# Turned gate/up product in a mixture of experts: weights stand, tokens stream

### What is the reference?

```python
E, K, CAP, H, I = 64, 6, 128, 512, 192
gx = xp[buf_tok]                                   # (E, CAP, H): up to 128 token rows for each expert
gu = jnp.einsum('ech,ehi->eci', gx, gate_up_proj)  # (E, CAP, 2 * I)
g, u = jnp.split(gu, 2, axis=-1)
hid = jax.nn.silu(g) * u                           # (E, CAP, I)
eo = jnp.einsum('eci,eih->ech', hid, down_proj) * buf_w[..., None]
routed = jnp.zeros((T + 1, h), x.dtype).at[buf_tok.reshape(-1)].add(eo.reshape(-1, h))[:T]
```

### What does the change do?

The gate/up product exchanges its operands: blocks of 128 weight columns stand, and the 128 turned tokens stream. There are three blocks by four chunks, and the product comes out with hidden columns in the partitions. The hidden turns and their copies go, with `hid`, `hT_done` and `hidT_ready`. VectorE's multiplication writes `hidT` directly, in three pieces of 64 partitions, since gate and up columns share the middle block. The silu takes 256 columns instead of 192. The transposes of expert e + 1 and their copy now stand ahead of the gate/up product of expert e instead of behind it.

```diff
-        eg = sb("eg", [P, I])
-        hid = sb("hid", [P, 2, 2 * I])
+        eg = sb("eg", [P, 2 * P])
...
-                def hid_turn(e):
-
-                    pe.wait_ge(hid_ready, e + 1)
-                    for i, c in enumerate((1, 2) if e % 2 else (0,)):
-                        last = nc.tensor.transpose(GU[e % 2][:, i * P:(i + 1) * P], hid[:, e // 2 % 2, c * P:(c + 1) * P], k.ident[:])
-                    last.then_inc(hT_done, 1)
+                def gate_up(e):
+
+                    pe.wait_ge(gu_in[e % U], 16 * (e // U + 1))
+                    pe.wait_ge(gxT_ready, e + 1)
+                    if e >= 2:
+                        pe.wait_ge(hid_ready, e - 1)
+                    for m in range(2 * I // P):
+                        for c in range(KC):
+                            last = nc.tensor.matmul(GU[e % 2][:, m * P:(m + 1) * P], gu_w[:, e % U, c, m * P:(m + 1) * P],
+                                                    gxT[:, e % 2, c, :], start=(c == 0), stop=(c == KC - 1))
+                    last.then_inc(gu_done, 1)
...
                 for e in range(E):
-                    pe.wait_ge(gu_in[e % U], 16 * (e // U + 1))
-                    pe.wait_ge(gxT_ready, e + 1)
-                    if e >= 2:
-                        pe.wait_ge(hidT_ready, e - 1)
-                    for c in range(KC):
-                        last = nc.tensor.matmul(GU[e % 2][:, 0:2 * I], gxT[:, e % 2, c, :], gu_w[:, e % U, c, :],
-                                                start=(c == 0), stop=(c == KC - 1))
-                    last.then_inc(gu_done, 1)
                     if e + 1 < E:
                         transposes(e + 1)
-                    if e:
-                        hid_turn(e - 1)
+                    gate_up(e)
                     for u in range(first_unit(e), first_unit(e + 1)):
                         unit(u)
                     if e >= 2:
                         (down_rest if e % 2 else down_first)(e // 2 - 1)
-                hid_turn(E - 1)
...
                 for e in range(E):
+                    if e + 1 < E:
+                        gx_copy(e + 1)
                     act.wait_ge(gu_done, e + 1)
                     if e:
                         act.wait_ge(hid_ready, e)
-                    nc.scalar.activation(eg[:], GU[e % 2][:, 0:I], ACT.Silu).then_inc(eg_ready, 1)
-                    if e + 1 < E:
-                        gx_copy(e + 1)
+                    nc.scalar.activation(eg[:], GU[e % 2][:, 0:2 * P], ACT.Silu).then_inc(eg_ready, 1)
...
+                def place_of(n):
+
+                    return n // 2, slice(n % 2 * REST, (n % 2 + 1) * REST)
+
                 def hidden(e):
 
                     v, q = e % 2, e // 2
                     dve.wait_ge(eg_ready, e + 1)
-                    if v == 0 and q >= 2:
-                        dve.wait_ge(hT_done, e - 2)
-                    nc.vector.tensor_tensor(hid[:, q % 2, v * I:(v + 1) * I], GU[v][:, I:2 * I], eg[:], ALU.mult).then_inc(hid_ready, 1)
-
-                def hidden_turned(e):
-
-                    v, q = e % 2, e // 2
-                    dve.wait_ge(hT_done, e + 1)
-                    nc.vector.tensor_copy(hidT[:, q % 2, v:1 + 2 * v, :].rearrange("p c q -> p (c q)"),
-                                          GU[v][:, 0:(1 + v) * P]).then_inc(hidT_ready, 1)
+                    if q >= 2:
+                        dve.wait_ge(dn_done, 2 * (q - 1))
+                    for i in range(3):
+                        g, u, h = place_of(i), place_of(3 + i), place_of(3 * v + i)
+                        last = nc.vector.tensor_tensor(hidT[h[1], q % 2, h[0], :], GU[v][u[1], u[0] * P:(u[0] + 1) * P],
+                                                       eg[g[1], g[0] * P:(g[0] + 1) * P], ALU.mult)
+                    last.then_inc(hid_ready, 1)
```

More of the change, by code:

```diff
@@ L242, in main_block @@
         g_in = [sem(f"eg_in{u}") for u in range(GX)]
-        gT_done, gxT_ready, gu_done, eg_ready, hid_ready, hT_done, hidT_ready, dn_done, y_ready = (
-            sem(s) for s in ("egT_done", "gxT_ready", "gu_done", "eg_ready", "hid_ready",
-                             "hT_done", "hidT_ready", "dn_done", "y_ready"))
+        gT_done, gxT_ready, gu_done, eg_ready, hid_ready, dn_done, y_ready = (
+            sem(s) for s in ("egT_done", "gxT_ready", "gu_done", "eg_ready", "hid_ready", "dn_done", "y_ready"))
         zeroed, sums_clear, sent = sem("zeroed"), sem("sums_clear"), sem("sent")
@@ L856, in transposes @@
                     last.then_inc(gT_done, 1)
-                def hid_turn(e):
-                    pe.wait_ge(hid_ready, e + 1)
-                    for i, c in enumerate((1, 2) if e % 2 else (0,)):
-                        last = nc.tensor.transpose(GU[e % 2][:, i * P:(i + 1) * P], hid[:, e // 2 % 2, c * P:(c + 1) * P], k.ident[:])
-                    last.then_inc(hT_done, 1)
+                def gate_up(e):
[8 more added lines that the diff above has]
+                    last.then_inc(gu_done, 1)
                 def down_first(q):
                     pe.wait_ge(dn_in[q % UP2], 16 * (q // UP2 + 1))
-                    pe.wait_ge(hidT_ready, 2 * q + 1)
+                    pe.wait_ge(hid_ready, 2 * q + 1)
                     if q:
@@ L873, in down_rest @@
                 def down_rest(q):
-                    pe.wait_ge(hidT_ready, 2 * q + 2)
+                    pe.wait_ge(hid_ready, 2 * q + 2)
                     if q:
@@ L1400, in _ @@
                     hidden(e)
-                    if e:
-                        hidden_turned(e - 1)
                     for u in range(first_unit(e), first_unit(e + 1)):
@@ L1409, in _ @@
                         statistics()
-                hidden_turned(E - 1)
                 scaled(E - 2)
```

### Where does the old version spend its time?

The page is one execution under the profiler, slowest core; times in us unless marked ns, Lnnn a source line. Parts: engine busy times, 40 slices in busy tenths (PEclk is TensorE's granted clock), DMA queues, the critical chain, the costliest instruction groups (busy, mean ns, idle before and its releaser), DMA issues.

```text
span 554.2 us, 6262 instructions
## 1 busy us (share of the span) xinstructions
PE 533.7 (96%) x2087; PEld 287.0 (52%) x2087; DVE 243.7 (44%) x617; ACT 164.4 (30%) x344; POOL 227.7 (41%) x221
## 2 busy tenths in 40 slices
PE   6999999899999999999999999999999999999995
PEld 3445554455455555555555555555555555554432
DVE  1876779999812322322222232132223222324771
ACT  5775797785121212112112211121221211210000
POOL 4062154764170644544445454534643643524000
PEclk9999999999999999999999999999999999999998
DMA  9956277779273999999999999999999999857992
GB/s 299 367 205 247 84 252 242 292 247 414 97 237 136 305 312 351 312 325 344 299 317 323 299 354 321 338 287 321 314 322 345 327 321 335 241 68 148 379 381 83
DMA packets 53992, 155.06 MB, mean 280 GB/s; under 512 B 7296, under 2 KB 8832, under 8 KB 52416
## 3 DMA queue, kind: packets, MB, share of 16 engines
q1 hardware_dynamic: 34192, 109.47, 52.9%
q0 software_dynamic: 16320, 40.39, 30.8%
q10 hardware_dynamic: 3440, 4.72, 2.4%
HBM read 116.28 MB, written 38.28 MB: 279 GB/s over the span
## 4 chain that ended last, share of the span: by engine, by line
PE 64%; DMA 13%; DVE 13%; issue 5%; SPq 2%; ACT 2%; POOL 0%; POOLq 0%; DVEq 0%; ACTq 0%
PE bank L897 27%; DMA out<-y,table 8%; PE bank L735 6%; PE bank L881 5%; PE bank L753 5%; PE bank L855 5%; PE bank L878 4%; PE bank L871 4%; PE bank L641 4%; DMA raw_down<-in_sh_down 3%; DMA gu_w<-out 2%; DVE x L1158 2%; DVE bn L1161 2%; PE bank L862 2%; DVE ones_hi L1223 2%
## 5 line engine op out<-in xcount | busy, mean ns | idle before, releaser
L897 PE MATMUL bank<-gu_w,gxT 128*128 128x384 f32 x512 | 178.9, 492 | 0.0
L897 PEld LDWEIGHTS bank<-gu_w,gxT 128*128 128x128 f32 x512 | 93.1, 190 | 79.1 <-issue 28.2
L564 POOL DMA_INDIRECT out<-y,table x33 | 52.2, 1582 | 162.1 <-DVE y L1389 155.8
L1097 ACT ACTIVATE eg<-bank 128x192 f32<-128x192 f32 x64 | 21.2, 332 | 262.5 <-PE bank L897 259.5
L1375 DVE TENSOR_TENSOR hid<-bank,eg 128x192 f32<-128x192 f32 x64 | 22.9, 358 | 169.5 <-ACT eg L1097 166.1
L735 PE MATMUL bank<-xnT,upT 128*128 128x512 f32 x192 | 88.5, 599 | 1.9 <-ACT sg L1000 0.7
L570 POOL DMA_INDIRECT gx<-rows_dram,table x64 | 63.3, 990 | 27.2 <-issue 18.9
L1389 DVE TENSOR_SCALAR y<-bank,gx 128x512 f32<-128x512 f32 x64 | 45.1, 746 | 55.4 <-PE bank L881 55.4
L641 PE MATMUL bank<-w,h1T 128*128 128x512 f32 x128 | 57.8, 594 | 0.0
L735 PEld LDWEIGHTS bank<-xnT,upT 128*128 128x128 f32 x192 | 34.2, 190 | 38.4 <-issue 32.9
L564 POOL DMA_INDIRECT odd_sum<-y,table x31 | 49.1, 1583 | 11.3 <-issue 10.0
(11 more groups left out here) (179 smaller groups left out, 511.2 us busy)
## 6 DMA issues: line engine op xcount, KB each, us to landing
gu_w<-in_gate_up SPq DMA_DIRECT2D x64, 768.0 KB, 7.9
dn_w<-in_down SPq DMA_DIRECT2D x32, 768.0 KB
x<-in_x SPq DMA_DIRECT2D x4, 1024.0 KB, 13.9
feat_dram<-feat SPq DMA_DIRECT2D x16, 256.0 KB
out<-shid SPq DMA_DIRECT2D x8, 512.0 KB
odd_sum<-shid SPq DMA_DIRECT2D x8, 512.0 KB
rows_dram<-rows ACTq DMA_DIRECT2D x4, 1024.0 KB, 9.0
gu_w<-out SPq DMA_DIRECT2D x4, 1024.0 KB, 10.3
```

What stands on the lines that cost most here:

```text
L564: pool.indirect_dma_start(sums[lane(e)], bass.IndirectOffsetOnAxis(ap=table[:, e:e + 1], axis=0), y[:, e % YB, :], None, compute_op=ALU.ad ...
L897: last = nc.tensor.matmul(GU[e % 2][:, 0:2 * I], gxT[:, e % 2, c, :], gu_w[:, e % U, c, :], start=(c == 0), stop=(c == KC - 1))
```

### How fast was the old version?

| | |
|---|---|
| median of 3 runs | 557.65 us (557.48 to 559.25) |
| span of the profiled execution, first to last instruction | 554.2 us |
| TensorE matmuls, busy (share of the span) | 533.7 us (96%) |
| VectorE busy | 243.7 us (44%) |
| ScalarE busy | 164.4 us (30%) |
| GpSimd busy | 227.7 us (41%) |
| gate/up matmuls, 512 records | 178.9 us, 492 ns mean |
| TensorE busy, 300 to 350 us | 50.00 of 50.00 us, granted clock 1.00 |
| mean granted TensorE clock, whole span | 0.996 |

### Did it help?

The kernel now needs 0.93% less time.

The changed kernel takes 553.1 us (median of 8 runs, 550.0 to 555.53) against 557.57 us (8 runs of the kernel before, beside it). The ratio is 0.9907, with an interval from 0.9879 to 0.9935: about 5 us faster. The profiled execution took 555.53 us, the longest of the eight, with a span of 552.4 us; its last part may not be typical, and the expert stage is the one to read.

What follows compares the result with a forecast made beforehand. The prediction took TensorE to bound the expert stage: 10.6 us won from the turns, 3.8 us given back by the product, net 6.8 us, up to 10.6. It forecast 550.0 us, between 544 and 558, with chance 0.79 of faster.

Steps and rivals of the forecast that it cites:

- TensorE bounds the stage: Expert stage: TensorE at 96% of the span, busy all 50 us from 300 to 350 us; only its own stream counts.
- the turns are worth 10.6 us: Hidden-row turns on TensorE: dropping them saves 0.33 us in each of 32 pairs, 10.6 us in all.
- weight loads overlap the stream: Gate/up product: loads of 141 or 190 ns hide under running passes, since row transposes come 0.11 us apart.
- the way to slower: Gate/up product: back-to-back 190 ns loads make it 4.56 us, ending at 674 us; slower overall had chance 0.15.
- the spacing: Gate/up product's 24 passes: 0.11 us each, 2.64 us in all, 0.06 over 2.58, giving back 3.8 us over 64 experts.
- the other bound: Gate/up product: if its passes stream without gaps, the gain reaches up to 10.6 us.
- break-even spacing of 117 ns: Gate/up product: pass spacing near 117 ns at which the change would neither gain nor lose.
- the 0.20 us: Behind the half-row matmuls: the extra 0.20 us (2.78 against 2.58) stays, now in front of the row transposes.
- both of its ends: Predicted gain for the kernel: net 6.8 us, up to 10.6 us if the passes stream without gaps.
- the tail: After the experts: the last scatter, 8.37 us, and the shared units behind it start as much earlier as the experts end.

### Why was the prediction right, and where its sum was off?

The main cause of the measured outcome: the turns of the hidden rows took 0.33 us of TensorE's time per pair of experts, all of it on the path, and the turned product gave back more than half of it, because 24 passes spaced by their weight loads take 2.68 us where 8 passes of 384 columns took 2.58 us. With the order moved and only the turns left out the kernel took 546.27 us against 556.88 (ratio 0.981); the full change takes 553.1 us against 557.57 (ratio 0.9907). In the expert stage, from the first row transposes to the statistics, that is 10.83 us won by dropping the turns and 6.41 us lost by the new product; the row transposes of the next expert, moved ahead of the product, win another 0.94 us, and the stage is 5.36 us shorter.

- That TensorE bounds the stage, and that the engines around it have room, held: TensorE is busy all 50 us from 300 to 350 us after the change, too. VectorE's multiplication rose from 22.9 us in 64 pieces to 55.7 us in 192, and nothing on the path moved with it.
- That the turns are worth 10.6 us held: 10.83 us in the stage.
- That weight loads overlap the stream, so that a spacing near 0.11 us is to be had, held, and the way to slower (back-to-back loads of 190 ns, 4.56 us for a product, 674 us in all) did not come. The loads show 192 ns each, but start 0.112 us apart, and with half the columns streamed they still do, so the times of load and stream do not add. The Trainium skill, "TensorE: Matmul & The Clock Gate", section "The mechanism", says in its list of what overlaps that loads overlap running matmuls only when their row groups differ; here both use all 128 rows and overlap, so the measurement decides against it. The same page's section "Step-by-step: what each phase is for", where the next tile's weights load while this tile's matmul runs, agrees.
- The term that was mis-sized is the spacing. The prediction took 0.11 us from the row transposes, whose loads last 141 ns, and made the product 2.64 us, 0.06 over the old one; it measured 2.68, 0.10 over. That is 2.6 us over 64 experts, 6.4 given back instead of 3.8. The limiter is the load, by exclusion: with 64 of the 128 tokens streamed the loads stayed 0.112 us apart and the product still took 2.63 us. So the other bound, passes without gaps and a gain of 10.6 us, was not open with 24 loads of 128 columns. The Trainium skill, "TensorE: Matmul & The Clock Gate", section "LDWEIGHTS (loading the stationary operand)", gives a load time of columns / 1.2 in ns; for 128 columns that is an estimate of 107 ns, and the trace's spacing of 0.112 us agrees to within 5 ns.
- The prediction's break-even spacing of 117 ns is too wide by its own terms. From 2.58 us, with 10.6 us over 64 experts (0.166 us) to give, it is 2.746 / 24 = 0.114 us; 117 ns comes out only if these are added to the 2.64 us of the new product. The measured 0.112 us stood closer to no gain at all than the prediction said.
- The prediction kept the 0.20 us that the matmul work behind the down product's half-row matmuls (64 of 128 rows) takes longer, and only moved it from the product to the transposes. It fell to 0.15 us there, 1.6 us over 32 pairs (0.94 us in the stage when the order alone was moved), which by luck makes up for part of the larger product. With 10.6 won, 6.4 given back and 1.6 won the rows sum to 5.8 us. The stage came out at 5.36 us less where the prediction's sum had 6.8, so the measured gain lies below both of its ends, and the predicted 550.0 us, set between 6.8 and 10.6, was 3 us too low.
- The prediction left out what the order of the transposes is worth, and the change needs it. With the next expert's row transposes and their copy moved ahead of the product in the old kernel alone the time was 556.37 against 556.88 us (ratio 1.000); with the new product but the old order it was 557.1 us (1.0005), the stage only 1.53 us shorter than before. The turns had given ScalarE's copy of the next token rows, 0.60 us, the time to end. Without them, and in the old order, the product's first load waits for that copy and is not covered: 2.79 us instead of 2.68. And the product that stands behind the half-row matmuls takes 2.88, as the 0.20 us are back on it.
- That the tail, the last scatter and the shared units behind it, starts as much earlier as the stage ends held only in part in the profiled execution, the longest of eight. The stage ended 5.3 us earlier, the last scatter started 3.7 us earlier, and the last block of shared units took 12.28 us instead of 10.58, with the granted clock at 0.50 (1.2 GHz) in its first part, behind a wait of 2.62 us. Over all runs the ratio gives 5.2 us, with an interval from 3.6 to 6.7 us, so the tail's share can't be told from it.

### What carries over to other kernels?

Exchanging the operands to get a product already turned trades transposes for weight loads. With as many columns streamed and loads of 128 columns, compare passes times the load spacing (here 24 x 0.112 us) with the old stream (2.58 us) before counting the transposes as won. Small work between two products may be what covers a copy: when it goes, look at which wait moves up, and put the producer one step earlier.

### What did the runs show of the hardware?

A 128-column float32 load and a 128-column float32 pass take almost the same time here. The loads of the new product start 0.112 us apart; a 384-column pass of the old one takes 0.32 us (2.58 us for 8), which makes 0.107 us an estimate for 128 columns. The longer of the two sets the spacing: with 64 of the 128 columns left out of the stream the loads stayed 0.112 us apart and the product became only 0.05 us shorter, which the down product behind it took back. The duration that a load shows, 192 ns, is not its cost in a row of loads.

The cost of going from half-row matmuls back to full ones depends on what comes next: 0.20 us in front of a product, whose loads show 190 ns, and 0.15 us in front of transposes, whose loads show 141 ns. The difference of 0.05 us is that of the two loads (190 - 141 ns), as if the first load there were not covered, and in the traces that load and the first matmul start together (at 327.39 us in front of a product, with the order put back; at 326.19 us in front of transposes, in the changed kernel). No run varies the load there, so this stays a reading of two rows.
